# One adding transfer per block, and maxima across partitions by matmul, in a graph attention layer

**Trace summary.** How to read it: one execution, slowest core, us unless ns; L and a number is a source line. 1 busy time by engine, 2 the same in 40 slices (tenths; PEclk the granted TensorE clock), 3 DMA queues, 4 the chain that set the end, 5 groups by cost and what they waited for, 6 DMA issues and landing times.

```text
span 1604.3 us, 25625 instructions
## 1 busy us (share of the span) xinstructions
PE 1527.6 (95%) x6801; PEld 1261.8 (79%) x6801; DVE 1386.4 (86%) x1892; ACT 1358.6 (85%) x1768; POOL 1291.8 (81%) x555
## 2 busy tenths in 40 slices
PE   6869999999998999999998999989999999999995
PEld 5758888888886888788886888768888888888884
DVE  8959999799977999699997899779997999889992
ACT  6868888998887898798897888778988989988882
POOL 2449888798877988598886988769887988879883
PEclk9979999999999999899999999999999999999998
DMA  9665555565555555475555555455555755565541
GB/s 322 215 225 209 196 198 185 181 224 194 200 197 149 191 204 188 144 222 196 186 205 144 209 196 197 180 148 209 185 199 172 224 201 184 191 177 208 198 169 27
DMA packets 112092, 306.77 MB, mean 191 GB/s; under 512 B 5280, under 2 KB 45472, under 8 KB 112048
## 3 DMA queue, kind: packets, MB, share of 16 engines
q1 hardware_dynamic: 96400, 297.82, 53.0%
q0 software_dynamic: 15648, 8.42, 4.3%
HBM read 281.02 MB, written 25.20 MB: 191 GB/s over the span
## 4 chain that ended last, share of the span: by engine, by line
PE 48%; issue 21%; ACT 13%; DVE 13%; POOL 2%; DVEq 1%; DMA 1%; ACTq 0%; POOLq 0%; SPq 0%
PE psum L933 14%; PE psum L927 14%; PE psum L929 14%; ACT psum L443 10%; DVE ring L712 9%; PE psum L888 3%; DVE psum L729 2%; ACT p_hi L465 1%; POOL p_lo L330 1%; PE psum L976 1%; PE psum L966 1%; ACT acc L491 1%; DMA ring<-adj_t 1%; DVEq L712 1%; DVE ring L635 1%
## 5 line engine op out<-in xcount | busy, mean ns | idle before, releaser
L330 POOL TENSOR_TENSOR p_lo<-ring,p_hi 128x1024 fp32r<-128x1024 f32 x512 | 1234.8, 2556 | 189.7 <-ACT p_hi L465 189.4
L712 DVE SCALAR_TENSOR_TENSOR ring<-psum,f,ring 128x512 f32<-128x512 f32 x1022 | 720.9, 746 | 138.5 <-ACT psum L443 132.6
L927 PE MATMUL psum<-p_hi,node_hi 128*128 128x512 f32 x2048 | 806.2, 394 | 3.4 <-ACT acc L491 1.9
L929 PE MATMUL psum<-p_hi,node_lo 128*128 128x512 f32 x2048 | 802.6, 392 | 0.0
L443 ACT ACTIVATE psum<-r_buf,neg_f,f 128x512 f32<-128x512 f32 x1022 | 751.5, 766 | 6.1 <-issue 6.0
L465 ACT ACTIVATE p_hi<-ring 128x1024 fp32r<-128x1024 f32 x511 | 541.8, 1060 | 149.6 <-PE psum L933 149.2
L729 DVE TENSOR_TENSOR psum<-psum,ring 128x1024 f32<-128x1024 f32 x504 | 615.5, 1221 | 0.1
L933 PE MATMUL psum<-p_lo,node_hi 128*128 128x512 f32 x2048 | 560.3, 392 | 22.2 <-POOL p_lo L330 22.2
L933 PEld LDWEIGHTS psum<-p_lo,node_hi 128*128 128x128 f32 x2048 | 387.4, 189 | 105.0 <-POOL p_lo L330 24.2
L927 PEld LDWEIGHTS psum<-p_hi,node_hi 128*128 128x128 f32 x2048 | 388.3, 190 | 86.7 <-ACT acc L491 5.0
L929 PEld LDWEIGHTS psum<-p_hi,node_lo 128*128 128x128 f32 x2048 | 388.4, 190 | 80.1
(11 more groups left out here) (73 smaller groups left out, 270.8 us busy)
## 6 DMA issues: line engine op xcount, KB each, us to landing
ring<-adj_t SPq DMA_DIRECT2D x256, 1024.0 KB, 4.7
x_sb<-x SPq DMA_DIRECT2D x16, 512.0 KB, 5.7
out<-ring SPq DMA_DIRECT2D x16, 512.0 KB, 3.0
x_plus_hw<-ring SPq DMA_DIRECT2D x16, 512.0 KB, 4.0
out<-acc POOLq DMA_DIRECT2D x14, 512.0 KB, 8.9
r_buf<-r_rows SPq DMA_DIRECT2D x7, 512.0 KB, 5.4
out<-ring POOLq DMA_DIRECT2D x2, 512.0 KB, 5.6
wx<-w SPq DMA_DIRECT2D x1, 256.0 KB, 3.8
```

The costliest lines, as they stand in the source:

```text
L330: nc.gpsimd.tensor_tensor(p_lo[:, k % LS, :], ring_f[:, k, :], p_hi[:, k % HS, :].bitcast(F32), ALU.subtract).then_inc(p_lo_ready, 1)
L712: nc.vector.scalar_tensor_tensor(out=ring_f[:, k, columns], in0=psum[:, W0 + half, :], scalar=f1[:, bass.ts(jt, 1)], in1=ring[:, k, column ...
L927: nc.tensor.matmul(psum[:, bank, :], node_hi[:, jt, features(bank)], p_hi[:, jt % HS, columns(bank)], start=(jt == 0), stop=False)
L929: nc.tensor.matmul(psum[:, bank, :], node_lo[:, jt, features(bank)], p_hi[:, jt % HS, columns(bank)], start=False, stop=False)
```

**Old kernel.**

| what | us |
|---|---|
| median of 3 runs | 1607.62 |
| the profiled execution, its own time | 1606.0 |
| its span | 1604.3 |
| TensorE busy | 1527.6 |
| VectorE busy | 1386.4 |
| ScalarE busy | 1358.6 |
| GpSimd busy | 1291.8 |

**Task.**

```python
# x: 8192 x 256 float32, adj: 8192 x 8192 int32 (0 or 1)
h = jnp.maximum(_layernorm(x, axis=-1), 0.0)        # "node"
hw = h @ W
s1 = hw @ a[:Fdim, 0]
s2 = hw @ a[Fdim:, 0]
e = jax.nn.leaky_relu(s1[:, None] + s2[None, :], negative_slope=0.01)
e = jnp.where(adj > 0, e, jnp.float32(NEG_INF))
att = jax.nn.softmax(e, axis=1)
return x + hw + att @ h
```

**Modification.** The buffer `acc` is laid out by rows of the output, so that a block goes out in one adding transfer of 1 KB pieces where there were two of 512 B pieces; the waits on `acc_stored` are renumbered. The two all-reduces on GpSimd become a matmul against the identity and a reduction on VectorE. The last low node part (`low_node(NG - 1, ...)`) is made after the factors are ready, behind the store of the turned factors.

```diff
-        acc = sb("acc", [P, KF, IB], F32)
+        acc = sb("acc", [P, TB, F], F32)
+        turned_acc = acc[:, :, :].rearrange("p t (k f) -> p t k f", f=P)
...
+        def bank_in_acc(bank):
+            tiles = slice(bank % IH * 4, (bank % IH + 1) * 4)
+            return turned_acc[:, tiles, bank // IH, :]
+
+        def bank_by_tiles(bank):
+            return psum[:, bank, :].rearrange("p (t f) -> p t f", f=P)
...
# GpSimd
-            pool.wait_ge(s2_max_ready, 1)
-            nc.gpsimd.partition_all_reduce(s2_max[:, 1:2], s2_max[:, 0:1], P, bass.bass_isa.ReduceOp.max)\
-                .then_inc(c_ready, 1)
-            low_node(NG - 1, XS - 1)
-
             pool.wait_ge(r_turned_ready, 1)
             pool.dma_start(r_dram, r_turned).then_inc(acc_stored, 16)
+
+            pool.wait_ge(factors_ready, 3)
+            low_node(NG - 1, XS - 1)
...
             def add_out(b):
 
                 pool.wait_ge(scaled, (b + 1) * TB)
-                for kf in range(KF):
-                    columns = slice(kf * P, (kf + 1) * P)
-                    pool.dma_start(out_t[:, bass.ts(b, TB), columns],
-                                   acc[:, kf, :].rearrange("p (t f) -> p t f", f=P), accum_op=ALU.add)\
-                        .then_inc(acc_stored, 16)
+                pool.dma_start(out_t[:, bass.ts(b, TB), :], acc[:, :, :], accum_op=ALU.add).then_inc(acc_stored, 16)
...
-            pool.wait_ge(lowest_done, 2)
-            nc.gpsimd.partition_all_reduce(too_low[:, 1:2], too_low[:, 0:1], P, bass.bass_isa.ReduceOp.max)\
-                .then_inc(too_low_ready, 1)
-            pool.wait_ge(acc_stored, 16 * (2 * NB + 1))
+            pool.wait_ge(acc_stored, 16 * (NB + 2))
...
# ScalarE, take_out and scale_out
-                    nc.scalar.activation(acc[:, bank // IH, bank % IH * 512:(bank % IH + 1) * 512], psum[:, bank, :],
-                                         ACT.Copy).then_inc(acc_free, 1)
+                    nc.scalar.activation(bank_in_acc(bank), bank_by_tiles(bank), ACT.Copy).then_inc(acc_free, 1)
...
-                    nc.scalar.activation(acc[:, :, it * P:(it + 1) * P],
-                                         psum[:, NACC // 2 + n // 2, n % 2 * F:(n % 2 + 1) * F]
-                                         .rearrange("p (k f) -> p k f", f=P),
+                    nc.scalar.activation(acc[:, it, :], psum[:, NACC // 2 + n // 2, n % 2 * F:(n % 2 + 1) * F],
                                          ACT.Copy, scale=denom[:, 1, it:it + 1]).then_inc(scaled, 1)
...
# VectorE, front
+            dve.wait_ge(s2_max_turned, 1)
+            nc.vector.tensor_reduce(s2_max[:, 1:2], psum[:, 1, 0:P], AX_X, ALU.max).then_inc(c_ready, 1)
             dve.wait_ge(c_ready, 1)
...
# VectorE, end
+            dve.wait_ge(denom_ready, NB)
+            nc.vector.tensor_reduce(too_low[:, 0:1], lowest[:, :], AX_X, ALU.min).then_inc(lowest_done, 1)
...
+            dve.wait_ge(lowest_turned, 1)
+            nc.vector.tensor_reduce(too_low[0:1, 0:1], psum[0:1, 0, 0:P], AX_X, ALU.min).then_inc(lowest_done, 1)
+            dve.wait_ge(lowest_done, 2)
+            nc.vector.tensor_scalar(too_low[0:1, 1:2], too_low[0:1, 0:1], LOWEST_SUM, None, ALU.is_lt)\
                 .then_inc(lowest_done, 1)
-            dve.wait_ge(too_low_ready, 1)
-            nc.vector.tensor_copy(second_pass[:, :], too_low[:, 1:2]).then_inc(second_pass_ready, 1)
+            dve.wait_ge(lowest_done, 3)
+            nc.vector.tensor_copy(second_pass[0:1, :], too_low[0:1, 1:2]).then_inc(second_pass_ready, 1)
...
# TensorE
+            pe.wait_ge(s2_max_ready, 1)
+            nc.tensor.matmul(psum[:, 1, 0:P], s2_max[:, 0:1].to_broadcast([P, P]), ident[:, :], start=True, stop=True)\
+                .then_inc(s2_max_turned, 1)
...
+            pe.wait_ge(lowest_done, 1)
+            nc.tensor.matmul(psum[0:1, 0, 0:P], too_low[:, 0:1], ident[:, :], start=True, stop=True)\
+                .then_inc(lowest_turned, 1)
```

More of the change, by code:

```diff
@@ L102, in gat_layer @@
         node = [ring_f[:, 2, :].rearrange("p (k f) -> p k f", f=F), ring_f[:, 3, :].rearrange("p (k f) -> p k f", f=F),
-                acc[:, 0, :].rearrange("p (k f) -> p k f", f=F), acc[:, 1, :].rearrange("p (k f) -> p k f", f=F)]
+                acc[:, 0:G, :], acc[:, G:2 * G, :]]
         node_t = [r_buf[:, 0, 0:2 * F], r_buf[:, 0, 2 * F:4 * F]]
@@ L119, in gat_layer @@
         node_sums = sums_sb[:, 0:F]
-        rows = acc[:, :, :].rearrange("p s (t f) -> p (s t) f", f=F)
+        rows = acc[:, :, :]
         x_loaded = [sem(f"x_loaded{s}") for s in range(XS)]
@@ L142, in gat_layer @@
         s2_max_ready = sem("s2_max_ready")
+        s2_max_turned = sem("s2_max_turned")
         c_ready = sem("c_ready")
@@ L169, in gat_layer @@
         lowest_done = sem("lowest_done")
-        too_low_ready = sem("too_low_ready")
+        lowest_turned = sem("lowest_turned")
         second_pass_ready = sem("second_pass_ready")
@@ L273, in _ @@
             with sp.If(sp.value_load(second_pass[0:1, 0:1]) > 0):
-                sp.wait_ge(acc_stored, 16 * (2 * NB + 1))
+                sp.wait_ge(acc_stored, 16 * (NB + 2))
                 sp.dma_start(s1_dram.rearrange("t p -> p t"), s1, allow_slow_non_contiguous=True)\
@@ L480, in take_out @@
                     if bank == 0:
-                        act.wait_ge(acc_stored, 32 * b + 16)
-                    nc.scalar.activation(acc[:, bank // IH, bank % IH * 512:(bank % IH + 1) * 512], psum[:, bank, :],
-                                         ACT.Copy).then_inc(acc_free, 1)
+                        act.wait_ge(acc_stored, 16 * b + 16)
+                    nc.scalar.activation(bank_in_acc(bank), bank_by_tiles(bank), ACT.Copy).then_inc(acc_free, 1)
             def scale_out(b, part):
@@ L535, in _ @@
             copy_sums(NB - 1)
-            act.wait_ge(acc_stored, 32 * (NB - 1) + 16)
+            act.wait_ge(acc_stored, 16 * (NB - 1) + 16)
             for n, bank in enumerate((0, 1)):
                 act.wait_ge(acc_ready, (NB - 1) * (NACC - 1) + 1 + 2 * n)
-                nc.scalar.activation(acc[:, 0, bank * 512:(bank + 1) * 512], psum[:, bank, :], ACT.Copy)\
-                    .then_inc(acc_free, 1)
+                nc.scalar.activation(bank_in_acc(bank), bank_by_tiles(bank), ACT.Copy).then_inc(acc_free, 1)
             act.wait_ge(denom_ready, NB)
@@ L767, in _ @@
             denominators(NB - 1, W0)
-            dve.wait_ge(acc_stored, 32 * (NB - 1) + 16)
+            dve.wait_ge(denom_ready, NB)
+            nc.vector.tensor_reduce(too_low[:, 0:1], lowest[:, :], AX_X, ALU.min).then_inc(lowest_done, 1)
+            dve.wait_ge(acc_stored, 16 * (NB - 1) + 16)
             for n, bank in enumerate((2, 3)):
@@ L773, in _ @@
                     dve.wait_ge(step_done, NB * T)
-                nc.vector.tensor_copy(acc[:, 1, n * 512:(n + 1) * 512], psum[:, bank, :]).then_inc(acc_free, 1)
+                nc.vector.tensor_copy(bank_in_acc(bank), bank_by_tiles(bank)).then_inc(acc_free, 1)
             dve.wait_ge(p_lo_ready, NB * T)
@@ L782, in _ @@
                                             denom[:, 1, it:it + 1], None, ALU.mult).then_inc(scaled, 1)
-            nc.vector.tensor_reduce(too_low[:, 0:1], lowest[:, :], AX_X, ALU.min).then_inc(lowest_done, 1)
-            dve.wait_ge(lowest_done, 1)
-            nc.vector.tensor_scalar(too_low[:, 0:1], too_low[:, 0:1], LOWEST_SUM, None, ALU.is_lt)\
+            dve.wait_ge(lowest_turned, 1)
+            nc.vector.tensor_reduce(too_low[0:1, 0:1], psum[0:1, 0, 0:P], AX_X, ALU.min).then_inc(lowest_done, 1)
+            dve.wait_ge(lowest_done, 2)
+            nc.vector.tensor_scalar(too_low[0:1, 1:2], too_low[0:1, 0:1], LOWEST_SUM, None, ALU.is_lt)\
                 .then_inc(lowest_done, 1)
-            dve.wait_ge(too_low_ready, 1)
-            nc.vector.tensor_copy(second_pass[:, :], too_low[:, 1:2]).then_inc(second_pass_ready, 1)
+            dve.wait_ge(lowest_done, 3)
+            nc.vector.tensor_copy(second_pass[0:1, :], too_low[0:1, 1:2]).then_inc(second_pass_ready, 1)
             dve.wait_ge(second_pass_ready, 1)
@@ L975, in turn_out @@
                         at = n % 2 * F + kf * P
-                        mm = nc.tensor.transpose(psum[:, bank + n // 2, at:at + P], acc[:, kf, it * P:(it + 1) * P],
+                        mm = nc.tensor.transpose(psum[:, bank + n // 2, at:at + P], turned_acc[:, it, kf, :],
                                                  ident[:, :])
```

**After the run.** New time over old: 0.976, so faster.

The changed kernel takes 1567.77 us, the median of 4 runs (1566.45 to 1570.4), against 1606.34 us of the kernel before (4 runs, 1604.1 to 1609.7). The ratio is 0.976, with a 95% interval from 0.9737 to 0.9783: 38.6 us less. The span of the profiled execution went from 1604.3 to 1565.7 us.

What follows compares the result with a forecast made beforehand. The prediction took TensorE to set the pace, 2.72 us per step of 12 products, with GpSimd's low part hidden. Gains of 16.6 + 12 + 4 = 33 us give 1607.6 - 33 = 1575 us, 8 times in 10 between 1567 and 1590.

Steps and rivals of the forecast that it cites:

- The loop over blocks: Block loop: one transfer per block ends GpSimd's stalls, so three TensorE waits of about 5.5 us go, 16.6 us.
- the clock at the front: Front: the gap kept TensorE's clock at 0.50 until about 122 us; returning sooner to 1.00 gives an estimated 2 us.
- The front: From the row maxima to the first low products: earlier maximum, no wait for low weights, sooner full clock; together 12 us.
- an earlier maximum: Front: a matmul and a reduction need about 1 us where 5.5 passed, so everything behind starts 4.5 us earlier.
- the first low weights: Front: TensorE's 5.6 us wait for them goes with the last low node part placed behind the factors.
- GpSimd's standstill of 10.4 us: Front, after the all-reduce and before the last low node part: goes with that part moved behind the factors.
- The tail: Kernel end: 3 us without the all-reduce plus 1 us on average for the last transfers' stall, 4 us in the sum.
- The all-reduce's part: Tail: the all-reduce starts 7.2 us after the last issue; without it the end follows the last landing, 3 us.
- the stall between the two last transfers: Tail: this 4.6 us stall may stay or go, counted as 1 us on average.
- The feared case: Block loop: the larger transfer waits or lands later every block, seven waits of 5.5 us, not three; +22 us, 1613 us.

**Why the prediction was right, and where its steps missed.**

The forecast was 1575 us, within 1567 and 1590; the changed kernel takes 1567.8 us, near the lower end. It is 38.6 us less than before, where 33 had been summed up.

The main cause is descriptor room, the SBUF space in which GpSimd keeps the entries for the pieces of its transfers. Before the change every block went out in two adding transfers of 512 B pieces, and three times in seven GpSimd stood some 7.5 us before it could issue the second, so that the low part of the weights came late and TensorE, which sets the pace, stood with it. With the two transfers put back alone the changed kernel took 1590.6 us instead of 1567.8, with three stalls again (22.4 us on GpSimd). That the second transfer waits for room was shown by halving the space: then all seven pairs stalled and the kernel took 1621.6 us; and with half the pieces in half the space exactly the same three pairs stalled as with all pieces in all space (one execution of each). The stall lasts until the first transfer has landed: that took 8.5 to 8.9 us from its issue, and in all 17 stalls of the loop the second was issued 0.15 to 0.42 us later. The Trainium skill, DMA: Bandwidth & Descriptors, section on SWDGE vs HWDGE vs iDMA, places the descriptors of GpSimd's transfers in a part of SBUF set aside for them. Where they lie no run here shows; that the size of the part matters they do, as halving it moved the number of stalls from 3 to 7.

With two transfers again, but each of half the tiles in 1 KB pieces, the kernel took 1574.9 us. So of the 22.8 us that the old form costs, 15.7 come with its shorter pieces and 7.1 with sending two transfers in place of one.

Point by point:

- The loop over blocks was priced at 16.6 us, three waits of TensorE of 5.5 us. Mechanism right, size too small: with the split put back the kernel lost 22.8 us, 7.6 a stall, and the traces differ by 21.9 us in that stretch. The missing term is the clock. After 5.7 us without work TensorE ran at 0.50 of full speed, its 1.2 GHz level, and the next step took 5.3 us instead of 2.7. The prediction reckoned with the clock at the front and left it out of the loop.
- The front was priced at 12 us (4.5 for an earlier maximum, 5.6 for the first low weights, 2 for the clock) and gave 14.1 by the traces; with the all-reduce put back on GpSimd alone the kernel took 1581.4 us, 13.6 more. The two waits were sized well: the maximum came 4.6 us sooner (0.87 us after the row maxima instead of 5.48), and the wait of 5.6 us for the first low weights went. The clock gave about 3 us in place of 2. The products that spread the turned factors took 2.05 us at full clock in place of 3.78 at 0.50, and TensorE had stood 0.96 us just before it began with the factors, in place of 6.55; behind them the clock was low again, but back at 1.00 from 107 us on, where before it was 0.50 until 120 us. The remaining 0.8 us was already there at the row maxima, and its cause was not tested. The traces do show a difference at the start of the kernel: before the change GpSimd stood 12.0 us before it finished the identity matrix, and TensorE began at 13.4 us in place of 10.0. That stall is in none of the other seven kernels, which all end without an all-reduce; they reach the row maxima 0.5 to 1.6 us sooner.
- Wrong: that GpSimd's standstill of 10.4 us, and with it TensorE's wait of 5.6 us, would go because the last low node part moved behind the factors. With the new order and the all-reduce together, GpSimd still stood 9.65 us before that part and TensorE waited 6.5 us. With the old order and no all-reduce TensorE waited 0.3 us. It was the all-reduce that kept GpSimd from its next tensor operation, and the 5.6 us came as forecast only because the change took the all-reduce away as well, which was luck. The Trainium skill, GPSIMD Engine Reference, section Instruction dispatch, gives about 6 us for loading the code of a kernel before its first call. The idle times of GpSimd before the all-reduces lie on both sides of it: 6.2 us at the front, of which 1.1 passed before the row maxima were done, and 7.2 us at the tail. What these times, and the longer one behind the all-reduce, are made of, no run here shows.
- The order was worth 3.7 us, which the prediction had not seen. With the low node part right behind the row maxima the kernel took 1571.5 us: GpSimd's operation (95.01 to 97.35 us) overlapped VectorE's small one, which took 2.23 us instead of 0.25 and ended just behind it. The Trainium skill, SBUF — State Buffer, section Who interferes with whom, says that VectorE in some modes and GpSimd share a pair of SBUF ports, and that who starts second waits for the whole instruction of the other. The trace agrees to 0.05 us.
- The tail was priced at 4 us and gave 2.7. The all-reduce's part was 3.7 us where 3 had been put down: from the issue of the last transfer to the end the kernel before took 10.6 us, the changed one 6.9. The 1 us put down for the stall between the two last transfers did not come, as that stall went from 4.6 to 5.6 us. It too ends when the first of the two has landed, which took 5.7 us before and 6.7 after.
- The feared case, that the large transfer would itself wait in each block, did not occur: no stall before any of the seven. Its landing takes 14.0 us where each of the small ones took 8.9, with no engine seen to wait for it.

Open is by what rule the room is given out. With two transfers of half the tiles in 1 KB pieces, as many pieces a block as the single transfer has, one pair of seven in the loop still stalled. The pair at the end of the kernel has as many pieces, of 1 KB too, and its second transfer stalled in all eight kernels, 4.6 to 5.9 us, at full and at half room. So the ratio of pieces to room does not tell alone whether a pair stalls, and what else counts was not worked out.

**What to carry to other kernels.**

Count the pieces of adding transfers against the descriptor space, and look for rare stalls ("issue" idle of GpSimd before a transfer): longer contiguous pieces and one transfer where two went back to back took them away here, and nothing was seen to be lost by it. Where a stall stays, it lasts until the earlier transfer has landed. Price a stall of TensorE as its length plus what it then loses at the lower clock, 2.6 us here. Keep an all-reduce off a GpSimd that has other work soon, and keep GpSimd's SBUF operations away from short VectorE operations on the critical chain.

**What the runs showed of the hardware that was not expected.**

- A GpSimd all-reduce whose own span is 0.38 us stands 6.1 to 7.2 us behind GpSimd's operation before it. GpSimd's next tensor operation came 10.4 us behind it, and 12.2 us behind it where the issue of a transfer lay between.
- The second of two adding transfers issued back to back, where it stalls, is issued 0.15 to 0.42 us after the first has landed: 17 stalls of 7.4 to 7.8 us in the loop, at full and half room, with 512 B and 1 KB pieces. Only how often it stalls changes (0, 1, 3 or 7 of 7).
- A VectorE operation of 128x64 took 2.23 us instead of 0.25 behind a GpSimd operation that had started 0.16 us before it.
